# The sorted experts' up weights placed over buffers of the slot stage and loaded during its last unit, and two distance products moved ahead of the final turns

### Which function is being tuned?

```python
x = x + L0_xattn(layernorm(x), ctx, ctx, mask)      # 16 heads of 16
x = x + L0_ffn(layernorm(x))                        # 8 experts, top 2
x = x + L1_xattn(layernorm(x), ctx)                 # three rounds of slot attention with a GRU cell
x = x + L1_ffn(layernorm(x))                        # one expert of 8 for each row

def L1_ffn(x):
    xn = rms_norm(x, scale)
    ids = argmin(|xn|^2 + |centroids|^2 - 2 xn @ centroids.T)
    for e in range(8):
        a, g = split(xn @ up_w[e])                  # 256 -> 2 * 512
        y = (a * silu(g)) @ down_w[e]               # 512 -> 256
        out = where(ids == e, y, out)
    return out + x
```

### What does the change do?

`up` is now allocated by `phase_3` at the right end of the on-chip memory, over buffers of the slot stage whose allocation ends before (`cx1`, `cT1`, `e3`, `un`, `qT3`, the diagonals, `h_hi/lo`, `u_hi/lo`). Its first four experts are loaded once the last unit's updates are turned, the other four once the last unit's `z` gates are done; the load in `phase_4` goes. `dT` moves into spare columns of the GRU weights. The `dt` pieces of groups 0 and 1 stand ahead of the two `fin` pieces in the order of the banks and of TensorE's program, no longer behind them. ScalarE's program is as it was.

```diff
-ROUTING_SIGNALS = ("s_in", "lnd", "nrm", "nxd", "t_up", "dt_up", "bk_up")
+ROUTING_SIGNALS = ("s_in", "lnd", "nrm", "nxd", "t_up", "dt_up", "bk_up", "u_in")
+EARLY = 4
...
+    with ExitStack() as lent:
+        cx = [t["cx0"], sb("cx1", [KP, GB, KT, D + 1])]
+        cT = [t["cT0"], sb("cT1", [P, GB, DC, KEYS])]
+        e, un = sb("e3", [KP, GB, KT, S]), sb("un", [S, 2, D])
+        qT = hsq = sb("qT3", [P, DC, GN])
+        diags = [sb(f"diag_{part}", [S, GN], F32R) for part in ("hi", "lo")]
+        hs = [[sb(f"h_{part}{g}", [P, DC, GN], F32R) for part in ("hi", "lo")] for g in range(2)]
+        us = [[sb(f"u_{part}{g}", [P, DC, GN], F32R) for part in ("hi", "lo")] for g in range(2)]
+
+    up = t["up"] = t["routes"].enter_context(nc.sbuf_tensor("z_up", [P, E1, DC, 2 * F1], F32, side="right"))
...
-    dT = [spent[1][:, g * S:(g + 1) * S] for g in range(NG - 1)]
+    dT = [wih[:, 0, GN:GN + S], wih[:, 1, GN:GN + S], whh[:, 0, GN:GN + S]]
...
-    AHEAD = (("tx", 0, 0), ("tx", 1, 0), ("tx", 0, 1), ("tx", 1, 1))
-    BEHIND = (("dt", 0, 0), ("dt", 0, 1), ("tx", 0, 2), ("tx", 1, 2), ("bk", 0, 0), ("bk", 0, 1), ("dt", 0, 2), ("bk", 0, 2))
+    AHEAD = (("tx", 0, 0), ("tx", 1, 0), ("tx", 0, 1), ("tx", 1, 1), ("dt", 0, 0), ("dt", 0, 1))
+    BEHIND = (("tx", 0, 2), ("tx", 1, 2), ("bk", 0, 0), ("bk", 0, 1), ("dt", 0, 2), ("bk", 0, 2))
...
         for g in range(NG):
+            if g == 2:
+                sp.wait_ge(x_pe, GB * UNITS)
+                for x in range(EARLY):
+                    sp.dma_start(up[:, x], a["up"][x].rearrange("(c p) n -> p c n", p=P)).then_inc(u_in, 16)
+            if g == 3:
+                sp.wait_ge(*pg_done("z", 1, UNITS - 1))
+                for x in range(EARLY, E1):
+                    sp.dma_start(up[:, x], a["up"][x].rearrange("(c p) n -> p c n", p=P)).then_inc(u_in, 16)
             sp.wait_ge(rt_up, LATE + 3 * (g + 1))
             sp.dma_start(t["x_rows"][...], x_ext[:, g * GB:(g + 1) * GB, :]).then_inc(t["rows_out"], 16)
...
-    up = sb("up", [P, E1, DC, HID2])
+    up = t["up"]
...
     @block.sync
     def _(sp):
-        for e in range(E1):
-            sp.dma_start(up[:, e], a["up"][e].rearrange("(c p) n -> p c n", p=P)).then_inc(u_in, 16)
```

More of the change, by code:

```diff
@@ L1397, in phase_3 @@
     scale, cT1, nx, ratio, dots_up = (t[k] for k in ROUTING)
-    s_in, lnd, nrm, nxd, t_up, dt_up, bk_up = (t[k] for k in ROUTING_SIGNALS)
+    s_in, lnd, nrm, nxd, t_up, dt_up, bk_up, u_in = (t[k] for k in ROUTING_SIGNALS)
     UNITS = NG * ROUNDS
@@ L1406, in phase_3 @@
     rsq, row_ms = t["rsq"], sb("row_ms", [KP, GB * KT])
-    cx = [t["cx0"], sb("cx1", [KP, GB, KT, D + 1])]
-    cT = [t["cT0"], sb("cT1", [P, GB, DC, KEYS])]
     hT = [sb(f"hT{g}", [P, DC, GN]) for g in range(HB)]
-    hs = [[sb(f"h_{part}{g}", [P, DC, GN], F32R) for part in ("hi", "lo")] for g in range(2)]
-    us = [[sb(f"u_{part}{g}", [P, DC, GN], F32R) for part in ("hi", "lo")] for g in range(2)]
     kr = [sb(f"kr{g}", [KP, GB * KT]) for g in range(2)]
@@ L1414, in phase_3 @@
     both, share = sb("both3", [S, 2, GB, 2]), sb("share3", [S, GB])
-    diags = [sb(f"diag_{part}", [S, GN], F32R) for part in ("hi", "lo")]
     halves = [sb(f"root_{part}", [S, GB], F32R) for part in ("hi", "lo")]
@@ L1418, in phase_3, with sb @@
     ms, rinv = sb("ms", [S, GB]), sb("rinv", [S, GB])
-    qT = hsq = sb("qT3", [P, DC, GN])
     nm, nb = sb("nm3", [KP, GB, KT]), sb("nb3", [KP, GB, KT])
-    e = sb("e3", [KP, GB, KT, S])
     es, er = sb("es3", [KP, GB, KT]), sb("er3", [KP, GB, KT])
-    uk, un = sb("uk", [S, 2, 2]), sb("un", [S, 2, D])
+    uk = sb("uk", [S, 2, 2])
     tr, tz = sb("tr", [P, DC, GN]), sb("tz", [P, DC, GN])
+    with ExitStack() as lent:
+        def sb(name, shape, dt=F32):
+            return lent.enter_context(nc.sbuf_tensor(name, shape, dt))
+        cx = [t["cx0"], sb("cx1", [KP, GB, KT, D + 1])]
[6 more added lines that the diff above has]
+    up = t["up"] = t["routes"].enter_context(nc.sbuf_tensor("z_up", [P, E1, DC, 2 * F1], F32, side="right"))
     hh, nn = whh[:, :, 0:GN], wih[:, :, 0:GN]
@@ L1429, in phase_3 @@
     sl = wv[:S]
-    spent = [part[:].rearrange("p i c m -> p (i c m)") for part in cT]
+    spent = cT[0][:].rearrange("p i c m -> p (i c m)")
     xn = [cx[0][:S, b // KT, b % KT, 0:D] for b in range(B - GB)]
-    xnT = [spent[0][:, g * DC * GN:(g + 1) * DC * GN].rearrange("p (c m) -> p c m", c=DC) for g in range(NG - 1)]
-    sq = spent[0][:S, (NG - 1) * DC * GN:(NG - 1) * DC * GN + D]
-    dT = [spent[1][:, g * S:(g + 1) * S] for g in range(NG - 1)]
+    xnT = [spent[:, g * DC * GN:(g + 1) * DC * GN].rearrange("p (c m) -> p c m", c=DC) for g in range(NG - 1)]
+    sq = spent[:S, (NG - 1) * DC * GN:(NG - 1) * DC * GN + D]
+    dT = [wih[:, 0, GN:GN + S], wih[:, 1, GN:GN + S], whh[:, 0, GN:GN + S]]
     pq, pg, pc, pu = (psum(n, [P, 2, 512]) for n in ("pq", "pg", "pc", "pu"))
@@ L2295, in phase_4 @@
     pt, pz, py, pk = (psum(n, [P, 512]) for n in ("pt4", "pz4", "py4", "pk4"))
-    u_in, made = sem("u_in"), sem("made")
+    made = sem("made")
     t_pe, dotd, backd = (sem(n) for n in ("t_pe", "dotd", "backd"))
@@ L2694, in program @@
             t.update({name: routes.enter_context(nc.semaphore("z_" + name)) for name in ROUTING_SIGNALS})
+            t["routes"] = routes
             with ExitStack() as own:
```

### Where does the old version spend its time?

The page is one execution under the profiler, slowest core; times in us unless marked ns, Lnnn a source line. Parts: engine busy times, 40 slices in busy tenths (PEclk is TensorE's granted clock), DMA queues, the critical chain, the costliest instruction groups (busy, mean ns, idle before and its releaser), DMA issues. The chain is left out here.

```text
span 987.6 us, 23720 instructions
## 1 busy us (share of the span) xinstructions
PE 919.9 (93%) x7955; PEld 821.9 (83%) x7955; DVE 738.4 (75%) x2233; ACT 554.2 (56%) x1522; POOL 466.2 (47%) x641
## 2 busy tenths in 40 slices
PE   3999999999999998996999999999999997299997
PEld 3788888888888787995888989989899885299996
DVE  3789999999998675876577777887777776545553
ACT  1888888888888677663334443334433336154441
POOL 8676777677765576773122122222122213334542
PEclk9999999999999899997999999999999996599999
DMA  9301000100000021226300004400000002811110
GB/s 265 110 20 37 19 20 20 37 20 20 20 21 1 24 73 63 78 81 175 127 1 1 1 1 126 131 15 20 1 1 1 1 1 69 337 37 43 41 38 8
DMA packets 39545, 51.96 MB, mean 53 GB/s; under 512 B 6028, under 2 KB 35489, under 8 KB 39427
## 3 DMA queue, kind: packets, MB, share of 16 engines
q1 hardware_dynamic: 37410, 45.82, 14.9%
q0 software_dynamic: 2016, 4.64, 1.7%
HBM read 46.74 MB, written 4.62 MB: 52 GB/s over the span
## 5 line engine op out<-in xcount | busy, mean ns | idle before, releaser
L626 ACT ACTIVATE cx<-cT,nmax 112x375 f32<-112x375 f32 x256 | 153.3, 601 | 10.7 <-DVE nmax L822 8.1
L814 DVE CUSTOM_DVE_ANT_0 cT<-ps,maskf 112x375 f32<-112x375 f32 x256 | 128.0, 541 | 8.3 <-PE ps L341 7.6
L354 PE MATMUL pt<-ident,cx 112*125 112x112 f32 x768 | 122.6, 283 | 3.3 <-DVE eT L830 1.7
L354 PEld LDWEIGHTS pt<-ident,cx 112*125 112x125 f32 x768 | 100.6, 187 | 26.4 <-issue 17.6
L2180 POOL TENSOR_TENSOR tr<-hT,wihT 128x448 f32<-128x448 f32 x24 | 27.6, 1151 | 182.7 <-ACT wihT L1796 182.7
L1769 ACT ACTIVATE e<-pc,nb,kr 125x112 f32<-125x112 f32 x144 | 62.1, 442 | 52.7 <-DVE nb L1926 52.7
L2358 PEld LDWEIGHTS e_ph<-e_xT,e_wt 128*128 128x128 f32 x672 | 79.6, 195 | 3.2 <-ACT e_wt L2437 2.2
L2358 PE MATMUL e_ph<-e_xT,e_wt 128*128 128x128 f32 x672 | 80.0, 278 | 1.7 <-ACT e_wt L2437 1.1
L940 DVE SCALAR_TENSOR_TENSOR x_ext<-ps,gates,x_ext 112x256 f32<-112x256 f32 x128 | 52.8, 477 | 24.7 <-PE ps L516 24.5
L1603 PEld LDWEIGHTS pc<-qT,cT 128*125 128x125 f32 x576 | 68.2, 189 | 3.3 <-ACT e L1769 1.2
L1614 PE MATMUL pu<-cx,e 125*112 125x257 f32 x288 | 69.9, 382 | 0.3
(11 more groups left out here) (367 smaller groups left out, 2742.6 us busy)
## 6 DMA issues: line engine op xcount, KB each, us to landing
e_up<-in_up_dram SPq DMA_DIRECT2D x8, 1024.0 KB, 12.1
ctxT<-in_ctxT_dram SPq DMA_DIRECT2D x16, 375.0 KB, 3.0
cx<-in_ctx_dram SPq DMA_DIRECT2D x48, 125.0 KB
cT<-in_ctxT_dram SPq DMA_DIRECT2D x16, 375.0 KB
rows<-in_ctx_dram SPq DMA_DIRECT2D x12, 375.0 KB
down<-in_down_dram SPq DMA_DIRECT2D x8, 512.0 KB, 6.9
down<-in_w_dram SPq DMA_DIRECT2D x2, 1024.0 KB, 12.3
x_rows<-x_ext SPq DMA_DIRECT2D x4, 455.0 KB, 3.6
```

The source lines that it names most:

```text
L354: m = pe.transpose(pt[:KP, j % 2, kt * S:(kt + 1) * S], ex[:, i % RING, kt * KP:(kt + 1) * KP], ident[:S, :S])
L626: act.activation(ex[:, i % RING, :], sm[:, i % RING, :], ACT.Exp, bias=nmax[par][:, i % H:i % H + 1], accum_out=esum[par][:, h:h + 1]).the ...
L814: dve.tensor_tensor_reduce(sm[:, i % RING, :], ps[:S, j, 0:KEYS], maskf[par][:], 1.0, -3.4028234e38, ALU.mult, ALU.max, mx[par][:, i % H:i ...
```

### How long did it take before?

| | |
|---|---|
| time before, median of 3 runs | 988.63 us (987.83 to 988.63) |
| the profiled execution: its time, its span | 989.34 us, 987.6 us |
| mean granted TensorE clock | 0.969 |
| TensorE, VectorE, ScalarE, GpSimd busy | 93%, 75%, 56%, 47% |
| `up` load: 8 transfers of 1,024 KB, median from issue to landing | 12.1 us |
| `x_rows` store: 4 of 455 KB, median to landing | 3.6 us |

### What did the forecast say?

Two stretches in series were taken to bound the kernel: slot stage's end to the barrier, and barrier to first expert tile. Savings of 2.8 + 2.8 = 5.6 us off 988.6 gave 983.0 us, range 980.8 to 985.2.

### What happened to the run time?

The kernel now needs 0.54% less time.

The changed kernel takes 983.09 us (median of 6 runs, 980.84 to 985.10) against 988.60 us before (6 runs, 985.96 to 988.77): a ratio of 0.9946, 95% interval 0.9928 to 0.9965. It is faster by about 5.5 us. Timed again beside three other kernels it took 982.57 us against 988.98, ratio 0.9923 (0.9907 to 0.9940).

The account below looks back on a forecast made before the run.

Parts of the forecast that it names:

- The gather: First gather of the last stage: falls from 6.00 us under the `up` load to about 3.2, another 2.8 us.
- The barrier: End of the slot stage: with both products ahead of the turns, ScalarE reaches its squares sooner; barrier moves by about 2.8 us.
- Two stretches in series: Slot stage's end up to the barrier, then barrier to first expert tile; savings of 2.8 us each add to 5.6.
- the weights no longer matter: Between barrier and first expert tile: weights are copied while the gather runs, so they no longer matter; no separate size given.
- The first tile: Expert tiles after the first gather: stay as they are, as does the low clock before them; no saving counted.
- The way to the slower side: 8 MB arriving beside last unit, final roots and stores delays operands or code, say 8 us: about 991 us; slower 0.03.
- about 830 us: End of the early `up` load, begun near 807 and 818 us, so that the first gather runs without it.

### Why was the prediction right, and where its steps were not?

The main cause of the gain is that both things that held the first expert tile went away together: the 8 MB load of the up weights, moved out of the last stage, and ScalarE's late distance copies, which had held the barrier. With the load moved, the first gather fell from 6.00 to 3.1 us and no engine waited for weights; with the two products ahead of the final turns, the last stage started 3.6 us earlier. With the load moved alone the kernel took 986.06 us, 2.9 less than before; with the order changed alone 987.95, 1.0 less; with both 982.57, 6.4 less, which is 2.5 more than the two added: with the order alone, the load, begun earlier, ended no earlier in the trace, and the first tile waited for it.

**The time.** 983.0 us was forecast, 983.09 and 982.57 were measured. That the first came within 0.1 us is partly luck: the barrier moved 0.8 us more than forecast and the first tile lost 0.5, and two timings of the same pair of kernels gave 5.5 and 6.4 us.

**The gather.** The prediction had the first gather fall from 6.00 us under the load to about 3.2, worth 2.8 us. It fell to 3.11 and 3.09 us in the two traces of the changed kernel and to 3.08 with the load moved alone. That is right in cause and size.

**The barrier, mis-sized.** The prediction had the last stage start 2.8 us earlier because ScalarE would get to its next work sooner; it took the low clock of 1.2 GHz for the two products and the final turns as given, 0.98 us for each product, final turns half a microsecond late and roots and store near level with ScalarE.
**"Two stretches in series", right only for the whole change.** The sum took each saving to be there by itself. With the order changed alone the stage started 3.6 us earlier, but TensorE then stood 3.7 us for weights: the load had begun 3.8 us earlier and ended at the same 859.2 us, as it took 27.1 us in place of 23.3. That the weights no longer matter was true because the load was moved as well. The trace of before had part of it: the copy of the first weights ended at 861.2 us and the turned rows were ready at 861.8, so what hung on the load and what hung on the gather were ready within 0.6 us of each other, and the chain of waits names only the later one. A faster gather alone could have gained little more than this 0.6 us, and any lengthening of the load beyond it holds the first tile. This is the timeline of before:

```profile
860.14 2.00 ACT L2437 ACTIVATE e_wt<-e_up 128x1024 f32 x2 [16.15 <-DMA e_up<-in_up_dram]
...
861.40 0.42 DVE L2562 COPY e_xT<-e_pt 128x256 f32<-128x256 f32 x1 [0.84 <-PE e_pt L2348]
```

**The first tile.** It was to stay as it is. In the traces it takes 6.52 us before and 7.00 and 6.89 after, as the clock comes back later in it; the other kernels had up to 7.73. With this and 0.57 us of one slow VectorE instruction in the trace of before (last section), 3.6 + 2.9 + 0.57 - 0.5 = 6.57 us in the trace.

**The way to the slower side.** The prediction feared that 8 MB arriving beside the last unit would slow it. From the last turned updates to the first turned rows it took 13.89 us before and 13.92 with the first half of the load beside it; from there to the last stage, with the second half, 15.44 us in place of 15.62 with the order as before, and 12.01 and 12.17 in place of 12.00 with the new order. "Trainium Architecture — The Big Picture" of the Trainium skill, under "What this means for kernel authors", says that engine lanes and DMA ports of the on-chip memory are separate and can't contend; this agrees with the 0.03 us. The load ended later than the "about 830 us" of the prediction: its second half, put near 818 us, 2 us ahead of the first turned rows, was issued 0.2 us behind them, and the load ended some 2 us after the last stage had begun. That came at no cost: the kernel with 4 MB put back into that stage reached its first expert product as early, 34.63 us after the first turned rows against 34.62 in the changed kernel.

**Open.** The order alone was 1.0 us faster when timed and 0.3 us slower in its one trace between the mark and the second tile (48.48 against 48.19 us). Why its load took 27.1 us in place of 23.3 isn't shown; the last store was issued 1 us ahead of it and not 4 as before, but a kernel with the new order and a load begun later wasn't tried. Nor is it settled how the 5.5 and 6.4 us of the two timed comparisons share in the 6.6 of the traces: the clock's stretches near 340 us and in the first tile differ between executions.

### What carries over to other kernels?

Where two things end within a microsecond of each other ahead of a stage, the chain of waits names one; price the removal of each alone and of both, as the pair here was worth 6.4 us and its halves 1.0 and 2.9. When a stage starts earlier, ask of each transfer in it whether it also ends earlier; here the load did not. The bulk load hurt the short gather only while both were in flight, so what counts is that it is finished before the gather starts; with half of it left in the stage, 5.1 us were still gained. When work is moved into a pause of TensorE, take its duration at the clock it will have there, and ask what the filled pause does to the clock of the work behind it.

### What did the runs show of the hardware?

- The first gather of 128 rows took 6.0 us in the three traces in which an 8 MB load was still running at some 410 GB/s beside it, and 3.08 to 3.15 us in the four in which it was over.
- The rate of the load, 403 to 426 GB/s in most full windows of 2 us, with one core running, lies above the limit of about 358 GB/s for one core's memory share that "DMA: Bandwidth & Descriptors" of the Trainium skill gives under Specifications, and under its fabric ceiling of 435.
- TensorE's clock fell with a pause of 1.66 us and stayed up with the pause filled. The higher clock ahead of the barrier wasn't kept: the first tile's 32 products took 5.25 to 6.45 us in the seven traces. With only the pause filled, the 0.85 us gained ahead of the barrier stood against 1.2 us lost in this tile; that the one brought the other isn't shown.
- The first scaling of a 128x256 tile on VectorE took 1.06 us in the trace of before and 0.48 to 0.49 in the other six. In the three kernels with the whole load in the last stage, GpSimd's addition ran beside it, and one of the two was long: 1.06 us on VectorE and 0.72 on GpSimd before, 0.48 and 1.02 in the other two. In the other four, GpSimd was still issuing gathers then and its addition came behind the scaling. So the change does away with this meeting, but the 0.57 us that it cost in the trace of before wasn't lost in the other two.
